# Zeroed tile for idle TensorE products, one weight block rounded by VectorE, last denominators by ScalarE and GpSimd, in a graph attention kernel

## The diff under test

TensorE's idle products read `warm_tile`, which VectorE sets to zero as its first instruction, in place of the identity from GpSimd; there are 10 of them ahead of the first transpose where there were 9. The high half of W_lin's first block is made by VectorE instead of ScalarE, with one semaphore for each block. In the last turn, for batches 2 and 3, ScalarE makes the epsilon term and GpSimd adds it to its root, both of which VectorE did; the last batch's shift is written to PSUM instead of SBUF. The store of batch 2 of the last group is issued by ScalarE instead of SyncE.

```diff
-    WARM = 9
+    WARM = 10
@@ sync
-        OUT_PARTS = ((out_done, 1, 0, 0, 2), (out_done, 2, 0, 2, 4), (out_done, 4, 1, 0, 2), (out_done_pool, 1, 1, 2, 3),
-                     (out_done, 5, 1, 3, 4))
+        OUT_PARTS = ((out_done, 1, 0, 0, 2), (out_done, 2, 0, 2, 4), (out_done, 4, 1, 0, 2), (out_done, 5, 1, 3, 4))
+        STORES = len(OUT_PARTS) + 1
@@ tensor
-                pe.wait_ge(const_ready, 1)
+                pe.wait_ge(warm_ready, 1)
                 for _ in range(products):
-                    pe.matmul(bank[:, 3, 0:128], ident[:, :], ident[:, :], start=True, stop=True)
+                    pe.matmul(bank[:, 3, 0:128], warm_tile[:, :], warm_tile[:, :], start=True, stop=True)
...
             warm(WARM)
+            pe.wait_ge(const_ready, 1)
             x_turn(0, 0)
@@ scalar
+            def last_epsilon(b):
+                act.wait_ge(const_base, 7)
+                act.wait_ge(context_mm, GROUP * LAST + b + 1)
+                act.activation(c_eps[:, b:b + 1], context_bank(LAST, b)[:, H:H + 1], ACT.Identity, scale=EPS_LN,
+                               bias=eps_last[:, 0:1]).then_inc(last_eps, 1)
...
             x_turn(0, 0)
-            first_linear_weight(0)
             x_turn(0, 1)
             first_linear_weight(1)
...
             context_square(LAST, 2)
+            last_epsilon(2)
             context_square(LAST, 3)
+            last_epsilon(3)
             rectify(LAST, 2)
+            act.wait_ge(out_done_pool, 1)
+            act.dma_start(out_g[1][:, 2:3], z[1][:, 2:3, :]).then_inc(out_stored, 16)
@@ vector
+            def first_linear_high(c):
+                dve.wait_ge(lin0_loaded[c], 16)
+                dve.tensor_copy(w[HI][:, 0, LIN, c], w_raw[:, 0, c]).then_inc(lin0_hi[c], 1)
...
             def context_scale(t, first, end, done):
                 own = slice(first, end)
+                if t == LAST and first >= 2:
+                    dve.wait_ge(last_den, first - 1)
+                    dve.reciprocal(c_inv[:, own], c_den[:, own]).then_inc(ctx_inv, 1)
+                    return
...
             def scale(t, b):
                 dve.wait_ge(ctx_square, GROUP * group_of(t) + b + 1)
+                if t == LAST and b >= 2:
+                    dve.wait_ge(last_eps, b - 1)
...
+            def shifted(t, b):
+                if t == LAST and b == GROUP - 1:
+                    return scaled(t, b)
+                return z[group_of(t)][:, b, :]
...
+            dve.memset(warm_tile[:, :], 0.0).then_inc(warm_ready, 1)
             x_statistics(0, 0)
...
             x_normalise(1)
+            first_linear_high(0)
             x_turn(0, 0)
             first_linear_weight(0)
...
-            context_epsilon(t, 2, 3)
             scale(t, 2)
             context_scale(t, 2, 3, 6)
             shift(t, 2, 6)
-            context_epsilon(t, 3, 4)
             scale(t, 3)
@@ gpsimd
+                pool.memset(eps_last[:, :], EPS_SUM * EPS_LN).then_inc(const_base, 1)
...
+            def last_denominator(b):
+                pool.wait_ge(ctx_std, TURNS + b)
+                pool.wait_ge(last_eps, b - 1)
+                pool.tensor_tensor(c_den[:, b:b + 1], c_root[:, group_of(LAST), b:b + 1], c_eps[:, b:b + 1],
+                                   ALU.add).then_inc(last_den, 1)
...
             context_std(LAST, 2, 3)
+            last_denominator(2)
             context_std(LAST, 3, 4)
+            last_denominator(3)
             residual(LAST, 2)
```

More of the change, by code:

```diff
@@ L74, in adj_gnn_kernel @@
         tri = sb("tri", [128, 128])
+        warm_tile = sb("warm_tile", [128, 128])
         lower = sb("lower", [128, 128])
@@ L77, in adj_gnn_kernel @@
         eps_col = sb("eps_col", [128, 1])
+        eps_last = sb("eps_last", [128, 1])
         table_touch = sb("table_touch", [128, 2])
@@ L170, in adj_gnn_kernel @@
         weight_lo = sems("weight_lo", len(WEIGHTS))
+        lin0_hi = sems("lin0_hi", CH)
         lin0_lo = sems("lin0_lo", CH)
+        warm_ready = sem("warm_ready")
         const_base = sem("const_base")
@@ L204, in adj_gnn_kernel @@
         ctx_eps = sem("ctx_eps")
+        last_eps = sem("last_eps")
+        last_den = sem("last_den")
         ctx_std = sem("ctx_std")
@@ L293, in _ @@
                 sp.dma_start(out_g[g][:, first:end], z[g][:, first:end, :]).then_inc(out_stored, 16)
-            sp.wait_ge(out_stored, 16 * len(OUT_PARTS))
+            sp.wait_ge(out_stored, 16 * STORES)
         @block.tensor
@@ L367, in last_bias @@
                 pe.wait_ge(project_lo, blocks_done(LAST, 3, 2))
-                pe.wait_ge(const_base, 6)
+                pe.wait_ge(const_base, 7)
                 pe.wait_ge(bias_hi, 1)
@@ L413, in product @@
                                      w[ws][:, 0, LIN, c, :], start=start, stop=stop)
-                pe.wait_ge(weight_hi[0], 1)
+                pe.wait_ge(lin0_hi[0], 1)
                 wait_hT(0, HI, 0)
@@ L424, in first_linears @@
                     product(b, HI, LO, 0)
-                pe.wait_ge(weight_hi[0], 2)
+                pe.wait_ge(lin0_hi[1], 1)
                 product(0, HI, HI, 1)
@@ L434, in first_linears @@
                     product(b, HI, LO, 1)
-                pe.wait_ge(weight_hi[0], 3)
+                pe.wait_ge(lin0_hi[2], 1)
                 for b in range(2):
@@ L584, in first_linear_weight @@
                 act.wait_ge(lin0_loaded[c], 16)
-                act.activation(w[HI][:, 0, LIN, c], w_raw[:, 0, c], ACT.Copy).then_inc(weight_hi[0], 1)
+                act.activation(w[HI][:, 0, LIN, c], w_raw[:, 0, c], ACT.Copy).then_inc(lin0_hi[c], 1)
             def x_turn(g, b):
@@ L798, in bias_centre @@
                 dve.tensor_scalar(own, own, bias_mv[:, 0:1], None, ALU.subtract).then_inc(bias_centred, 1)
+            def first_linear_high(c):
+                dve.wait_ge(lin0_loaded[c], 16)
+                dve.tensor_copy(w[HI][:, 0, LIN, c], w_raw[:, 0, c]).then_inc(lin0_hi[c], 1)
             def first_linear_weight(c):
-                dve.wait_ge(weight_hi[0], c + 1)
+                dve.wait_ge(lin0_hi[c], 1)
                 dve.tensor_tensor(w[LO][:, 0, LIN, c], w_raw[:, 0, c], w[HI][:, 0, LIN, c].bitcast(f32),
@@ L976, in shift @@
                 dve.wait_ge(ctx_normed_dve, scaled_before(t, b) + 1)
-                dve.scalar_tensor_tensor(out=z[group_of(t)][:, b, :], in0=scaled(t, b),
+                dve.scalar_tensor_tensor(out=shifted(t, b), in0=scaled(t, b),
                                          scalar=c_inv[:, b:b + 1], in1=b_row[:, :], op0=ALU.mult,
@@ L986, in residual @@
                 own = slice(first, end)
-                dve.scalar_tensor_tensor(out=z[g][:, own, :], in0=z[g][:, own, :], scalar=0.0, in1=x_in[g][:, own, :],
+                source = shifted(t, first).unsqueeze(1) if end - first == 1 else z[g][:, own, :]
+                dve.scalar_tensor_tensor(out=z[g][:, own, :], in0=source, scalar=0.0, in1=x_in[g][:, own, :],
                                          op0=ALU.max, op1=ALU.add).then_inc(out_done, 1)
+            dve.memset(warm_tile[:, :], 0.0).then_inc(warm_ready, 1)
             x_statistics(0, 0)
@@ L1180, in setup @@
                 pool.memset(half_pow[:, :], 0.5).then_inc(const_base, 1)
+                pool.memset(eps_last[:, :], EPS_SUM * EPS_LN).then_inc(const_base, 1)
                 pool.memset(mean_of_rows[:, :].bitcast(f32), 1.0 / 128).then_inc(const_base, 1)
-                pool.wait_ge(const_base, 6)
+                pool.wait_ge(const_base, 7)
                 pool.memset(h_lin[HI][:, :, H:H + 1].bitcast(f32), 1.0).then_inc(const_ready, 1)
@@ L1189, in first_linear_weight @@
             def first_linear_weight(c):
-                pool.wait_ge(weight_hi[0], c + 1)
+                pool.wait_ge(lin0_hi[c], 1)
                 pool.tensor_tensor(w[LO][:, 0, LIN, c], w_raw[:, 0, c], w[HI][:, 0, LIN, c].bitcast(f32),
```

## The program it belongs to

```python
h = maximum(layernorm(x), 0)                     # x: 64 x 128 x 384, eps 1e-5
for l in range(2):
    m_left, m_right = h @ W_left[l].T, h @ W_right[l].T
    u_left, u_right = h @ m_left.T / sqrt(384), h @ m_right.T / sqrt(384)
    u = u_left * triu(adj) + u_right * triu(adj, 1).T
    e = exp(u) * adj
    attention = e / (e.sum(2, keepdims=True) + 1e-10)
    ctx = attention @ (h @ W_lin[l].T + b_lin[l])
    h = relu((ctx - mean(ctx)) / (std(ctx, ddof=1) + 1e-3) * ln_a[l] + ln_b[l])
out = x + h
```

## Where the time went without the edit

| what | before |
|---|---|
| time, median of 3 runs | 124.33 us (124.33 to 125.44) |
| time of the profiled execution | 124.44 us |
| its span, slowest core | 122.7 us |
| PE busy | 115.0 us (94%) |
| DVE busy | 93.8 us (76%) |
| ACT busy | 62.6 us (51%) |
| POOL busy | 9.1 us (7%) |
| PE in the chain that ended last | 90% |

### Its profile

One profiled execution on the slowest core, in us unless ns is written; L12 is line 12 of the kernel. 1 busy time (PEld: TensorE's weight loads), 2 busy tenths in 40 slices (PEclk: granted clock), 3 DMA queues, 4 the chain that ended last, 5 costly groups with the idle time before them and its releaser, 6 DMA issues.

```text
span 122.7 us, 1891 instructions; the slowest of 8 cores (121.9 to 122.7 us)
## 1 busy us (share of the span) xinstructions
PE 115.0 (94%) x680; PEld 104.5 (85%) x680; DVE 93.8 (76%) x226; ACT 62.6 (51%) x130; POOL 9.1 (7%) x24
## 2 busy tenths in 40 slices
PE   4999999999999999999999999999999999999900
PEld 4988888878988888999988888999999999999700
DVE  0767588989686869775799999645969989687891
ACT  4154548496665615756435656637475214732630
POOL 5012000000000030000000020000002200020060
PEclk9999999999999999999999999999999999999995
DMA  3999968999600000000000000000000030300023
GB/s 112 169 255 303 304 141 222 99 137 279 237 18 0 5 0 0 0 0 0 0 5 0 0 0 0 0 0 5 0 0 3 0 128 5 128 0 0 18 110 128
DMA packets 8184, 8.63 MB, mean 70 GB/s; under 512 B 1264, under 2 KB 8176, under 8 KB 8176
## 3 DMA queue, kind: packets, MB, share of 16 engines
q1 hardware_dynamic: 8176, 8.52, 27.1%
HBM read 6.95 MB, written 1.57 MB: 69 GB/s over the span
## 4 chain that ended last, share of the span: by engine, by line
PE 90%; DVE 3%; ACT 2%; issue 1%; POOL 1%; POOLq 0%
PE bank L360 41%; PE bank L404 17%; PE bank L449 14%; PE bank L508 6%; PE bank L302 4%; PE bank L412 3%; PE bank L310 3%; PE bank L327 2%; DVE z L977 1%; ACT e_full L652 1%; DVE u_sum L894 0%; DVE em_full L901 0%; ACT hT_full L646 0%; DVE z L987 0%; POOL c_root L1197 0%
## 5 line engine op out<-in xcount | busy, mean ns | idle before, releaser
L360 PE MATMUL bank<-hT,w 128*128 128x512 f32 (+1 forms) x270 | 53.7, 351 | 0.0
L360 PEld LDWEIGHTS bank<-hT,w 128*128 128x128 f32 x270 | 43.3, 188 | 6.3
L404 PE MATMUL bank<-w,hT 128*128 128x384 f32 x126 | 24.8, 344 | 0.0
L626 ACT ACTIVATE nT<-bank 128x512 fp32r<-128x512 f32 (+1 forms) x30 | 15.1, 509 | 15.8 <-PE bank L360 15.8
L404 PEld LDWEIGHTS bank<-w,hT 128*128 128x128 f32 x126 | 21.6, 188 | 0.5 <-ACT hT L589 0.5
L851 DVE TENSOR_TENSOR nT<-bank,nT 128x512 fp32r<-128x512 f32 (+1 forms) x30 | 17.2, 581 | 4.2 <-ACT nT L626 3.9
L449 PE MATMUL bank<-nT,hT 128*128 128x256 f32 x144 | 18.9, 285 | 0.0
L449 PEld LDWEIGHTS bank<-nT,hT 128*128 128x128 f32 x144 | 18.2, 191 | 0.4 <-DVE nT L851 0.2
L632 ACT ACTIVATE h_lin<-lin_full 128x384 fp32r<-128x384 f32 x15 | 7.8, 525 | 8.5 <-DVE lin_full L857 8.3
L508 PE MATMUL bank<-h_lin,expT 128*128 128x386 f32 (+1 forms) x48 | 10.2, 342 | 0.2 <-ACT h_lin L637 0.2
L857 DVE TENSOR_TENSOR lin_full<-bank,bias_row 128x384 f32<-128x384 f32 x15 | 8.2, 552 | 2.0 <-PE bank L404 2.0
(11 more groups left out here) (77 smaller groups left out, 118.9 us busy)
## 6 DMA issues: line engine op xcount, KB each, us to landing
x_in<-in_x_dram SPq DMA_DIRECT2D x8, 192.0 KB, 7.4
w_raw<-in_L_gnn_W_left_dram SPq DMA_DIRECT2D x2, 576.0 KB, 9.4
w_raw<-in_L_gnn_W_right_dram SPq DMA_DIRECT2D x2, 576.0 KB, 10.5
out_dram<-z SPq DMA_DIRECT2D x3, 384.0 KB, 2.7
w_raw<-_L_gnn_W_lin_turned_dram SPq DMA_DIRECT2D x3, 192.0 KB, 5.0
w_raw<-_L_gnn_W_lin_turned_dram SPq DMA_DIRECT2D x1, 576.0 KB, 13.0
adjT<-in_adj_turned_dram SPq DMA_DIRECT2D x2, 256.0 KB, 7.9
adj_in<-in_adj_dram SPq DMA_DIRECT2D x2, 256.0 KB, 7.9
```

The lines of the kernel that those rows point to most:

```text
L360: mm = pe.matmul(project_bank(k, first, end), w[ws][:, layer, m, o, c * 128:(c + 1) * 128], hT[g][hs][:, o, first * S:end * S], start=(i = ...
L404: mm = pe.matmul(linear_bank(t, b)[:, 0:H], hT[g][hs][:, c, b * S:(b + 1) * S], w[ws][:, layer, LIN, c, :], start=(i == 0 and not own_bias ...
L626: act.activation(nT[HI][:, c, first:end, m, :], project_bank(k, first, end).rearrange("p (b i) -> p b i", i=S), ACT.Copy).then_inc(project ...
```

## Forecast, written ahead of the run

The prediction took TensorE, busy for 94% of the span, to bound the kernel. From 124.33 us it took 0.2 us at the start and 0.1 us for the store, giving 124.0 us, range 123.2 to 124.7.

## Timing with the edit

Run time stayed within half a per cent, down by 0.43%.

| what | before | changed |
|---|---|---|
| time, median of 22 runs each | 124.56 us | 124.01 us |
| ratio, changed to before | | 0.9957 (95%: 0.9941 to 0.9974) |
| time of the profiled execution | 124.44 us | 124.30 us |
| its span, slowest core | 122.7 us | 122.6 us |
| median span of the eight cores | 122.5 us | 122.0 us |

What follows compares the result with a forecast made beforehand.

Steps and rivals of the forecast that it cites:

- The sum: Whole kernel: 124.33 us less 0.2 us at the start and 0.1 us for the store gives 124.0 us.
- the premise: TensorE, busy 94% of the span, is touched only in the first eight microseconds and the tail behind its last product.
- The start: Ahead of the first projections: idle products begin near 1.1 instead of 1.62 us; gain 0.2 us, up to 0.5.
- the rise follows their start: First transposes: if TensorE's rate rises with the idle work's start, it comes some 0.5 us sooner.
- VectorE's rounding of W_lin's block: At the start: it fills a gap of VectorE ahead of 7.15 us; the adverse case had it delay the first hT by 0.3 us.
- The tail's arithmetic: Last turn: GpSimd's root still ends at 118.15 us, its addition follows; last reciprocal stays near 118.67 us, within 0.1 us.
- the 0.55 us of a root: Tail, strongest adverse case: GpSimd's additions take as long as its roots; with the other setbacks the kernel takes about 124.8 us.
- The store on ScalarE's queue: End of the kernel: moving that store to ScalarE frees SyncE's queue for the last one, worth 0.1 us at most.
- The range and the chances: Whole kernel: 123.2 to 124.7 us; faster by over 1% 0.09, within 1% 0.86, slower by over 1% 0.05.

## Review

### Why the prediction was right in its number and wrong in its reasons

The forecast was 124.0 us and the measured median 124.01, beside 124.56 for the kernel before (ratio 0.9957, 0.9941 to 0.9974). That they meet so closely is luck. The sum took 0.3 us off a first median of 124.33 us (three runs); measured, 0.55 us came off a median of 124.56 (22 runs), and for another reason. For the main cause the step that failed is the premise: it let the change touch TensorE only in the first eight microseconds and in the tail behind its last product, and so put the middle of the kernel at nothing. The main cause lies in that middle. The new 4-byte tile pushes every tile allocated behind it by 32 bytes, so that hT, the transposed h that TensorE reads in its linear products, scores and projections, starts on a multiple of 64 bytes instead of 32 past one, and the same products take less time. From the first projection to the bias products of the last turn the kernel took 94.91 us before and 94.48 after. With 32 unused bytes alone put into the kernel before, that stretch took 94.48 us and the time fell by the ratio 0.9961 (0.9932 to 0.9991); with the whole change but the small tile allocated last, it took 94.92 us and the ratio was 0.9980 (0.9944 to 1.0015), not told from none. With hT moved alone it took 94.03 to 94.07 us on the four cores with the shortest, so hT's start is enough, and moving the other tiles along gives part of it back.

**The start** (0.2 us, up to 0.5, from a TensorE rate that rises sooner if idle work starts sooner). The idle products did begin at 1.12 instead of 1.62 us. The step that failed is that the rise follows their start. It differs from core to core within one execution: before, the first three transposes took 0.90 us on four cores and 0.55 to 0.66 on the others, and after, 0.81 to 0.87 on six and 0.52 on two, at a granted clock that the profile shows as 1.00 on the cores that were looked at. The first projection starts at 15.78 us before and 15.68 after (medians of cores, which spread by 0.8 us), so of the 0.2 us at most half shows. With the start's changes alone the kernel showed no difference, ratio 0.9987 (0.9956 to 1.0018), an interval that neither shows 0.2 us nor excludes it. VectorE's rounding of W_lin's block cost nothing, as forecast: on one core it ran from 6.18 to 6.53 us, and VectorE then still waited 0.37 us for ScalarE's hT.

**The tail's arithmetic** (last reciprocal stays within 0.1 us, since GpSimd's root and its new addition end no sooner). The root did keep its place, 6.66 us behind the last bias products in both kernels, but the reciprocal moved from 7.73 to 7.53 us behind them. The step that failed took GpSimd for the limit: before, the root ended at 118.15 us and VectorE's addition began only at 118.49, behind its own scale, which stood behind its epsilon term. With that addition on GpSimd (0.19 us, not the 0.55 us of a root, which the forecast had feared) and the epsilon term on ScalarE (0.25 us), the way from the bias products to the last residual sum shrank from 8.59 to 8.39 us.

**The store on ScalarE's queue** (it frees SyncE's queue for the last store, a gain of at most 0.1 us). The sign was wrong. The queue was freed: the last store is issued 0.03 us behind the last sum, and 0.24 us behind it with batch 2's store put back on SyncE's queue. The step left out what two stores issued close together cost. Issued 0.17 us behind the other, the last store took 2.42 us to land; it took 2.13 us before the change (0.42 us behind), 2.15 with the store put back (0.39 us behind) and 1.91 with the other left out. From the last residual sum to the end it took 2.54 us before and 2.84 after, 2.77 with the store put back and 2.34 without it. So the store's queue gained nothing, and the tail's 0.20 us, which came with the two stores closer together, was lost again.

So the parts by stage are -0.10 us at the start (not told from the spread of the cores), -0.43 in the middle, -0.20 and +0.30 in the tail: -0.43 us, where the median span fell by 0.5. The range and the chances held. The same change in a kernel whose tiles do not shift by it gains nothing that these runs could tell from none, as the ratio 0.9980 (0.9944 to 1.0015) with the small tile allocated last shows.

### What to carry to other kernels

A diff that allocates a tile moves every tile behind it, and that alone can be worth more than what the diff is about: when products that nobody touched change their pace, compare the tiles' start addresses first, and time the new tile by itself, unused, in the old kernel. Where TensorE bounds the kernel, try its operands at 0 and at 32 bytes past a multiple of 64, each tile by itself. An earlier last store is worth little if it then lands upon another: look at the time from the last sum to the span's end as well as at the sum. And before a slowest core is read for a change, compare it with the others: here one late load of weights cost single cores some 1 us, about twice the gain.

### What the runs showed of the hardware that was not expected

TensorE's pace in these products of split halves (fp32r in the profile's rows) depends on where tiles start. Linear products (384 columns of W_lin streamed past hT) take 3.17 us for eighteen, 176 ns each, with hT 32 bytes past a multiple of 64, and 3.12 us, 173 ns, with hT on one, the weights on one in both. Projections that stream 512 columns of hT go from 234 ns (6.32 us for 27) to 233. Score products with hT as weights and nT as the stream take 2.16 us for eighteen with both 32 past, 2.15 with both on a multiple, and 2.10 with hT on one and nT, with the other tiles that were left, 32 past. So it is not simply that aligned is better. Nor do a product's own operands settle it: the last turn's 36 projections take 4.24 us with all tiles moved and 4.10 with hT moved alone, with hT and the weights on a multiple of 64 in both. Which addresses get in each other's way, and why, is open: only these two offsets were tried. The Trainium skill's page "SBUF — State Buffer", section "Operand start alignment", tells where an operand may start, says that this is about legality and not speed, and that its runs timed nothing. Both offsets here are multiples of an fp32 element's 4 bytes and so legal by it, and the times above differ all the same.

The rate of the first products rises at times that differ by more than a microsecond between the cores of one execution of one program: before, core 5 was through its nine idle products (x18 in the profile's count) in 3.70 us where the others took 4.17 to 4.21, while core 3's second three transposes, at 7.31 us, still took 0.73 us where most cores took 0.49. The profile shows a granted clock of 1.00 on both cores in these stretches, so that column does not show the difference.

The last store's time to land depends on how close it is issued behind the one before it: 2.42 us at 0.17 us behind, 2.13 and 2.15 at 0.42 and 0.39, and 1.91 alone.
